# Thirteen tables selected instead of twelve, and the work around them placed anew, in a recommendation kernel on one core

### What is the reference?

```python
e = jnp.stack([tbl_f[ids[:, f]] for f in range(26)], axis=1)   # 512 x 26 x 128
T = concatenate([r_dense[:, None, :], e], axis=1)              # 512 x 27 x 128
Z = einsum('bnd,bmd->bnm', T, T)[:, iu0, iu1]                  # 351 pairs of each sample
h = concatenate([Z, r_dense], axis=1)                          # 512 x 479
h = maximum(h @ W_top1 + b_top1, 0)                            # 479 x 512
h = maximum(h @ W_top2 + b_top2, 0)                            # 512 x 256
y = h @ W_top3                                                 # 256 x 1
```

### What was edited?

A thirteenth table is selected, so 118 chunks instead of 108 and 52 gathers instead of 56. GpSimd splits W_top2 behind its last gather, in place of ScalarE and VectorE. The unused slots of `featT` are cleared in three pieces at the head (one by ScalarE, two by VectorE) instead of at once by VectorE behind the last one-hot. One chunk of the first table is direct instead of three, and the spreads of ids stand before chunks 1 and 4. The warm-up multiplies a tile of zeros, five times instead of three. The pairs of tile 0 come ahead of `pack` 1, the splits of W_top1 and dense come at other places between the products, and the scores of both halves are rows.

```diff
-SELECTED_COUNT = 12
+SELECTED_COUNT = 13
+PAD_COLUMNS = 2 * P * (SLOTS - FEATURES)
-WARM_UP_PRODUCTS = 3
+WARM_UP_PRODUCTS = 5
+SPREAD_AT = 1, 4
-DIRECT = 3
+DIRECT = 1
@@ schedule
-        P0[0], ("weights_in", 0), ("dense_low", 0), row, P0[1], ("weights_in", 1), P0[2], row,
-        P0[3], ("pack", 0), P1[0], P1[1], row,
-        ("pack_act", 0), ("weights_in", 2), P1[2],
-        P1[3], ("pack", 1), ("pairsT", 0),
-        P2[0], ("pack_act", 1), row, P2[1], ("dense", 0), ("pairsT", 1),
-        P2[2], row, ("layer1", 0), row,
+        P0[0], row, P0[1], ("weights_in", 0), P0[2], row, ("dense_low", 0),
+        P0[3], ("pack", 0), P1[0], ("pack_act", 0), row, P1[1], ("weights_in", 1),
+        P1[2], ("pairsT", 0), row,
+        P1[3], ("pack", 1), P2[0], ("pack_act", 1), P2[1], ("dense", 0), ("pairsT", 1),
+        P2[2], ("layer1", 0), row,
@@ tiles and views
+        zeros = sb("zeros", [P, P])
-        y_row = sb("y_row", [1, SAMPLES])
-        y_col = sb("y_col", [P, PAIR_TILES])
+        y_row = sb("y_row", [1, B])
+        def padding(first, end):
+            return featT[:, first:end].rearrange("p t g b s -> p (t g b) s")[:, :, FEATURES:SLOTS]
@@ gpsimd, behind the gathers
+            high, low, parts, first, cols = high_low(LOADS - 1)
+            from_raw = raw[0:parts, (LOADS - 1) % RAW_BUFFERS, first:cols]
+            pool.wait_ge(raw_landed[(LOADS - 1) % RAW_BUFFERS], raw_landed_at(LOADS - 1))
+            pool.wait_ge(chunk_selected, CHUNK0[-1])
+            pool.wait_ge(load_high, LOADS - 1)
+            nc.gpsimd.tensor_copy(high, from_raw).then_inc(load_high, 1)
+            pool.wait_ge(load_high, LOADS)
+            pool.wait_ge(load_low, LOADS - 1)
+            nc.gpsimd.tensor_tensor(low, from_raw, high.bitcast(fp32), ALU.subtract).then_inc(load_low, 1)
@@ scalar, ahead of the first ids_in
+            pad = padding(1, 3)
+            nc.scalar.activation(pad, partition[:].broadcast_to([P, PAD_COLUMNS]).rearrange("p (n s) -> p n s", s=SLOTS - FEATURES),
+                                 ACT.Identity, scale=0.0).then_inc(padding_set, 1)
@@ vector
+            nc.vector.memset(zeros[:], 0.0).then_inc(zeros_set, 1)
             nc.vector.memset(packed[:, :, BIAS_AT:], 0.0).then_inc(packed_set, 1)
...
             nc.vector.tensor_copy(ones_at[:], identity[:, 0:SELECTED_COUNT]).then_inc(ones_ready, 1)
+            nc.vector.memset(padding(0, 1), 0.0).then_inc(padding_set, 1)
...
             nc.vector.tensor_copy(ids_16[:], ids_rows[:]).then_inc(ids_16_ready, 1)
+            nc.vector.memset(padding(3, 4), 0.0).then_inc(padding_set, 1)
...
                     if n == SELECTED_COUNT - 1:
-                        nc.vector.memset(featT[:].rearrange("p t g b s -> p (t g b) s")[:, :, FEATURES:SLOTS], 0.0
-                                         ).then_inc(padding_set, 1)
@@ tensor
-                    pe.wait_ge(identity_ready, 1)
+                    pe.wait_ge(zeros_set, 1)
                     for _ in range(n):
-                        nc.tensor.matmul(rowsT[:, 0, :], identity[:], identity[:], start=True, stop=True)
+                        nc.tensor.matmul(rowsT[:, 0, :], zeros[:], zeros[:], start=True, stop=True)
...
-                        if 1 <= m < SPREAD_FIRST:
-                            spread(m, m)
+                        if m in SPREAD_AT:
+                            table = SPREAD_AT.index(m) + 1
+                            spread(table, table)
...
-                        for o in range(N2):
-                            for t in range(PAIR_TILES):
-                                last = nc.tensor.matmul(score_col[:, t:t + 1], h2T[:, o, P * t:P * (t + 1)],
-                                                        b2_w3[:, 1, o:o + 1], start=(o == 0 and t == 0),
-                                                        stop=(o == N2 - 1 and t == PAIR_TILES - 1))
+                    nc.tensor.matmul(score, b2_w3[:, 1, 0:1], h2T[:, 0, :], start=True, stop=False)
+                    pe.wait_ge(h2_by_dve, n + 1)
+                    nc.tensor.matmul(score, b2_w3[:, 1, 1:2], h2T[:, 1, :], start=False, stop=True)
```

More of the change, by code:

```diff
@@ L230, in build @@
         rows_landed = [sem(f"rows_landed{s}") for s in range(len(GATHERED))]
+        zeros_set = sem("zeros_set")
         identity_zeroed = sem("identity_zeroed")
@@ L308, in build @@
         score = rowsT[0:1, 0:SAMPLES // P, :].rearrange("p f b -> p (f b)")
-        score_col = rowsT[:, 0, 0:PAIR_TILES]
         def table_parts(n, first=0, end=MAX_PLACES):
@@ L358, in _ @@
                              ).then_inc(b2_w3_landed, 16)
[L359 to L363, removed]
+            out_by_pair = out.rearrange("(t b) o -> t o b", b=SAMPLES)
+            for n in range(PAIRS):
+                sp.wait_ge(y_done, n + 1)
+                sp.dma_start(out_by_pair[n], y_row[:, SAMPLES * n:SAMPLES * (n + 1)]).then_inc(stored[n], 16)
             for n in range(PAIRS):
@@ L412, in load_in @@
                     act.wait_ge(chunk_selected, CHUNK0[n - PART_BUFFERS + 1])
-                elif n == LOADS - 1:
-                    act.wait_ge(chunk_selected, CHUNK0[-1])
                 nc.scalar.copy(high, raw[0:parts, n % RAW_BUFFERS, first:cols]).then_inc(load_high, 1)
@@ L490, in _ @@
                     act.wait_ge(y_summed, n + 1)
-                    nc.scalar.copy(*((y_col[:], score_col) if n == 0 else (y_row[:], score))).then_inc(y_done, 1)
+                    nc.scalar.copy(y_row[:, SAMPLES * n:SAMPLES * (n + 1)], score).then_inc(y_done, 1)
         @block.vector
@@ L498, in load_in @@
                     dve.wait_ge(chunk_selected, CHUNK0[n - PART_BUFFERS + 1])
-                elif n == LOADS - 1:
-                    dve.wait_ge(chunk_selected, CHUNK0[-1])
                 dve.wait_ge(load_high, n + 1)
@@ L660, in _ @@
                         pe.wait_ge(dense_copied, 1)
-                        pe.wait_ge(padding_set, 1)
+                        pe.wait_ge(padding_set, 3)
                         pe.wait_ge(ids_rel_done, SELECTED_COUNT)
@@ L750, in _ @@
                     pe.wait_ge(h2_by_act, n + 1)
-                    if n == 0:
-                        pe.wait_ge(h2_by_dve, 1)
-                        for o in range(N2):
-                            for t in range(PAIR_TILES):
-                                last = nc.tensor.matmul(score_col[:, t:t + 1], h2T[:, o, P * t:P * (t + 1)],
-                                                        b2_w3[:, 1, o:o + 1], start=(o == 0 and t == 0),
-                                                        stop=(o == N2 - 1 and t == PAIR_TILES - 1))
[L759 to L764, removed]
+                    nc.tensor.matmul(score, b2_w3[:, 1, 0:1], h2T[:, 0, :], start=True, stop=False)
+                    pe.wait_ge(h2_by_dve, n + 1)
+                    nc.tensor.matmul(score, b2_w3[:, 1, 1:2], h2T[:, 1, :], start=False, stop=True
+                                     ).then_inc(y_summed, 1)
 def pair_row(a, b):
```

### What does the profiler show before the change?

The page is one execution under the profiler, slowest core; times in us unless marked ns, Lnnn a source line. Parts: engine busy times, 40 slices in busy tenths (PEclk is TensorE's granted clock), DMA queues, the critical chain, the costliest instruction groups (busy, mean ns, idle before and its releaser), DMA issues.

```text
span 113.7 us, 2587 instructions
## 1 busy us (share of the span) xinstructions
PE 103.8 (91%) x962; PEld 85.9 (76%) x962; DVE 87.7 (77%) x214; ACT 70.4 (62%) x132; POOL 63.7 (56%) x63
## 2 busy tenths in 40 slices
PE   4899999889969999999999998979489999989992
PEld 4345887578757888888888797969379999979970
DVE  3889989599699999999998649999991279861230
ACT  5267663889998395957515389996464277460411
POOL 2778777777787777877877777767710000000000
PEclk9999999999999999999999999999976999999999
DMA  2997999999999998555281122112210000000000
GB/s 77 257 252 157 264 232 243 247 233 247 247 223 242 234 203 249 119 183 173 87 231 46 46 69 52 52 46 52 63 32 0 0 6 0 6 0 0 0 0 0
DMA packets 6687, 13.84 MB, mean 122 GB/s; under 512 B 2466, under 2 KB 3756, under 8 KB 6676
## 3 DMA queue, kind: packets, MB, share of 16 engines
q1 hardware_dynamic: 4740, 9.97, 35.3%
q0 software_dynamic: 1792, 3.67, 13.0%
q10 hardware_dynamic: 144, 0.05, 0.2%
HBM read 13.68 MB, written 0.01 MB: 120 GB/s over the span
## 4 chain that ended last, share of the span: by engine, by line
PE 60%; DVE 13%; ACT 11%; DMA 7%; issue 5%; SPq 2%; POOL 1%; DVEq 0%; POOLq 0%
PE sums L641 15%; PE sums L643 14%; DMA raw<-tbl 7%; PE gram L675 7%; PE sums L716 6%; DVE products L397 4%; PE rowsT L653 3%; ACT table_h L415 3%; PE sums L721 3%; ACT featT L459 2%; PE rowsT L738 2%; ACT w_h L415 2%; PE sums L638 2%; PE mlpT L738 2%; PE rowsT L615 1%
## 5 line engine op out<-in xcount | busy, mean ns | idle before, releaser
L385 POOL DMA_INDIRECT rows<-tbl,idx_sb x56 | 62.9, 1124 | 18.3 <-PE sums L643 8.2
L641 PE MATMUL sums<-onehot,table_h 125*128 125x512 f32 x105 | 42.6, 406 | 1.7 <-DVE onehot L510 1.7
L643 PE MATMUL sums<-onehot,table_l 125*128 125x512 f32 x105 | 41.0, 391 | 0.0
L510 DVE TENSOR_SCALAR onehot<-ids_rel 125x512 fp32r<-125x512 f32 x106 | 38.0, 429 | 0.0
L641 PEld LDWEIGHTS sums<-onehot,table_h 125*128 125x128 f32 x105 | 19.7, 188 | 7.1 <-DVE onehot L510 3.2
L643 PEld LDWEIGHTS sums<-onehot,table_l 125*128 125x128 f32 x105 | 19.8, 188 | 3.9 <-issue 0.2
L447 ACT COPY featT<-sums 128x512 f32<-128x512 f32 (+1 forms) x12 | 12.8, 1068 | 13.4 <-PE sums L643 13.2
L502 DVE TENSOR_TENSOR table_l<-raw,table_h 125x1280 fp32r<-125x1280 f32 (+2 forms) x12 | 15.8, 1318 | 3.5 <-ACT table_h L415 3.1
L675 PE MATMUL gram<-featT 128*64 128x52 f32 x512 | 17.2, 224 | 0.5 <-DVE products L397 0.3
L675 PEld LDWEIGHTS gram<-featT 128*64 128x64 f32 x512 | 16.0, 139 | 2.2 <-issue 1.7
L459 ACT COPY featT<-rowsT 128x512 f32<-128x512 f32 (+1 forms) x16 | 16.0, 1002 | 0.5 <-PE rowsT L653 0.4
(11 more groups left out here) (71 smaller groups left out, 98.4 us busy)
## 6 DMA issues: line engine op xcount, KB each, us to landing
raw<-tbl SPq DMA_DIRECT2D x6, 560.0 KB
raw<-tbl SPq DMA_DIRECT2D x5, 448.0 KB
raw<-w SPq DMA_DIRECT2D x3, 512.0 KB
ids_all<-ids_stored SPq DMA_DIRECT2D x9, 128.0 KB, 7.6
rows<-tbl,idx_sb POOLq DMA_INDIRECT x56, 5.1
raw<-tbl SPq DMA_DIRECT2D x6, 65.0 KB
raw<-tbl SPq DMA_DIRECT2D x1, 280.0 KB
raw<-tbl SPq DMA_DIRECT2D x5, 52.0 KB
```

Of the source, the lines that this page charges most:

```text
L385: pool.indirect_dma_start(rows[:, t % 2, s, :], None, tables[f], bass.IndirectOffsetOnAxis(ap=idx_sb[:, t, f:f + 1], axis=0)).then_inc(row ...
L510: nc.vector.tensor_scalar(onehot[0:SELECT_PARTS, n % ONEHOTS, :], ids_rel[0:SELECT_PARTS, k % IDS_BUFFERS, :], float(c), None, ALU.is_equa ...
L641: nc.tensor.matmul(dst, table_h[0:SELECT_PARTS, n % PART_BUFFERS, c, :], hot, start=(c == 0), stop=False)
L643: nc.tensor.matmul(dst, table_l[0:SELECT_PARTS, n % PART_BUFFERS, c, :], hot, start=False, stop=(c == PLACES[n] - 1)).then_inc(chunk_selec ...
```

### How long did it take before?

| what | value |
|---|---|
| time, median of 3 | 115.7 us |
| profiled execution, its own time / its span | 115.46 us / 113.7 us |
| granted TensorE clock, mean | 0.985 |
| TensorE busy | 103.8 us (91%) |
| VectorE busy | 87.7 us (77%) |
| ScalarE busy | 70.4 us (62%) |
| GpSimd busy (56 gathers) | 63.7 us (56%), last gather issued at 81.86 us |
| DMA share 6 to 12 / 12 to 18 / 18 to 24 us | 0.86 / 1.00 / 1.06 |
| granted clock 75 to 80 / 80 to 90 / 90 to 100 us | 1.00 / 0.83 / 1.00 |
| first pair products / first layer-1 products / layer 2 of the first two tiles | from 64.95 / 85.75 / 98.08 us |

### What was expected?

The prediction took TensorE and VectorE to bound the table stage, DMA the head, and VectorE the middle stage up to the first layer. Terms summed to +0.5 us, taken as -0.7 us with smaller waits: 115.0 us, range 112.7 to 117.2.

### What happened to the run time?

The kernel now needs 3.3% more time.

The changed kernel takes 118.56 us (median of 10 runs, 118.20 to 120.19); the kernel before takes 115.82 us beside it (10 runs). The ratio is 1.033, 95% interval 1.0263 to 1.0397: slower. The profiled execution has a time of 118.63 us and a span of 116.8 us, 3.1 us above the span before.

The account below looks back on a forecast made before the run.

Parts of the forecast that it names:

- The added table: Table stage, where TensorE and VectorE are full: a thirteenth table moves the stage's end by about +5.0 us.
- The head: Start of kernel: one plain chunk instead of three frees its buffer near 8.2 us, -1.5 us; five warm-up products, +0.2 us.
- The middle stage: Behind the tables up to the first layer: VectorE sets the pace, and its relief shortens TensorE's waits.
- the wait and the split: Before the first layer: TensorE's 2.1 us wait for pairs_l closes and W_top2's split leaves the path, together -2.3 us.
- smaller waits: Middle stage: waits shorter than 0.6 us also shrink with VectorE's relief, taking the total from +0.5 to -0.7 us.
- The group of rows fewer in this stage: Middle stage: one group of gathered rows less to process, -0.5 us.
- The clock: First layer: without the wait ahead, the clock holds and twelve matmuls take 1.44 us instead of 2.23, -0.8 us.
- The gathers: Behind the tables: last gathers come only every 1.25 us, and the fourth row group is wanted earlier, +0.8 us.
- The scores: Scores laid out as a row instead of columns, -0.4 us.
- The rival of the prediction: DMA limits the head, a row group's gather wait drops the clock: about 118.3 us; slower as an outcome had 0.16.

### Why was the prediction wrong?

The forecast was 115.0 us, within 2% of before; measured were 118.56 us, slower by 3.3%. The main cause of the slowdown is the thirteenth table: it lengthens a stage in which TensorE has no gap. With the table alone added to the kernel before, two executions took 117.99 and 118.68 us, as much as the whole change. The rest of the change was to win about 6 us, and these runs show no gain from it; with twelve tables and all the rest of the change the kernel took 120.38 us, slower still, mostly by GpSimd's arithmetic stopping VectorE. Two steps failed: the gain of the head, and above all the gain of the middle stage. The profiled executions have it by stages:

| stretch | before | thirteenth table alone | changed |
|---|---|---|---|
| start to the last table's copy | 64.31 us | 68.90 us | 69.61 us |
| to the first pair products | 0.64 us | 0.65 us | 0.64 us |
| first pair products to first layer | 20.80 us | 19.74 us | 19.64 us |
| first layer to layer 2 | 12.33 us | 11.25 us | 11.51 us |
| layer 2 to the end | 15.62 us | 15.56 us | 15.40 us |
| span | 113.7 us | 116.1 us | 116.8 us |

**The added table, forecast at +5.0 us: right.** With the table alone added to the kernel before, the table stage ended 4.59 us later; with the table alone taken from the changed kernel, 4.79 us earlier.

**The head, forecast at -1.5 + 0.2 us: wrong.** One chunk of the first table instead of three was to be multiplied from the unsplit fp32 rows (a plain chunk), so that its buffer comes free for the next transfer earlier. The failed step is "With one plain chunk the buffer comes free near 8.2 us [...] so I count -1.5 us". At thirteen tables the changed head ended the table stage at 69.61 us, the old head at 68.90 us. No gain of 1.5 us is in that, but the sign isn't certain: the same new head ended it at 69.25 and 69.77 us in two other kernels that differ only behind it, the old one at 69.08 us when it was put back into the changed kernel. I priced the hole of the DMA engines and let TensorE off; even the hole was too large, as a share of 0.86 over 6 us leaves 0.84 us below a full share, and 1.2 us below the 1.06 that follows. The transfer was indeed issued earlier (at 9.27 instead of 10.31 us, later than 8.2 because the queue first waited for the stored ids), and ScalarE's wait for raw tables fell from 4.1 to 0.5 us. But TensorE sat idle for 0.75 us behind its one plain chunk, and its next matmuls took 0.43 us each until 13.2 us. In the kernel before they took 0.23 us from 10.3 us on. With three plain chunks back, the stage ended 0.53 us earlier, and the waits for raw tables were back at 3.3 us: in these executions each head loses to one limit what it wins from the other.

**The middle stage, forecast at -2.3 us for the wait and the split and about -1.2 us for smaller waits, less 0.3 us for rows and gathers: the largest miss.** From the first pair products to the first layer it shortened by 1.16 us, and by 1.06 us with the table alone, which had none of the reorder. The step that failed is "with the pairs of tile 0 ahead of pack 1 this wait should close", taken as a gain by itself. TensorE's wait for the low half of the pairs did close. With the table alone it stayed at 1.8 us, and the stretch was as short. In its place TensorE waited for packed pairs, 1.6 us in the changed kernel and 3.1 us in each of two kernels with the same order. Where the 1.16 us come from stands in the chains, at the three steps ahead of the first layer. Before:

```profile
82.87 0.52 PE mlpT L704 x3
83.39 1.31 PE gram L675 x32
84.70 1.05 PE rowsT L653 x4
```

The thirteenth table alone:

```profile
87.11 0.52 PE mlpT L704 x3
87.63 1.07 PE gram L675 x32
88.70 0.59 PE rowsT L653 x4
89.29 1.43 PE sums L716 x12
```

The changed kernel:

```profile
88.30 0.52 PE mlpT L720 x3
88.82 1.07 PE gram L691 x32
89.89 1.63 PE sums L732 x12
```

From the first pair products to the turn of the packed pairs (`mlpT`) the changed kernel took 18.05 us, the kernel before 17.92 us and the table alone 17.56 us. So up to there nothing was won. The 1.16 us are the pair products at the full clock (0.24 us) and the group of rows that the new order puts elsewhere (1.05 us at the lower clock), less 0.13 us. The group of rows fewer in this stage, forecast at -0.5 us, was worth nothing with the table alone: VectorE began its half of the W_top2 split 12.03 us after the first pair products, and 12.06 us before.

The reorder cost about what the split's move to GpSimd won. Four kernels with thirteen tables, one profiled execution of each, give the stretch from the first pair products to the first layer as:

| | split of W_top2 on ScalarE and VectorE | on GpSimd |
|---|---|---|
| old order | 19.74 us | 20.95 us, of which 2.2 us a collision |
| new order | 21.28 us | 19.64 us |

Down the first column, the new order costs 1.54 us; the two kernels differ in the head and the other small parts of the change too, and the clock fell to 0.50 from 82 to 84 us in the second alone. Along the second row, the freed split wins 1.64 us. The two cancel. In the trace the cost of the order is VectorE waiting for ScalarE. The old order has ScalarE's halves of the two W_top1 splits at 71.42 and 73.17 us, early in the stage, and one wait of 1.0 us of VectorE for them. The new one has them at 73.46 and 81.69 us, the second behind a pack, a copy of rows and the product copies, and VectorE stands still 1.0 and 1.1 us ahead of its own halves. I had read TensorE's wait for VectorE as the thing to close and had not walked the new order along ScalarE.

**The clock, forecast at -0.8 us: nearly met (-0.60 us), by luck.** I said that the clock would hold since the wait ahead of it closed. It fell all the same: the changed kernel has a granted clock of 0.50 from 82 to 84 us (the lower level, 1.2 GHz), after TensorE had been busy only 0.99 of the 2 us from 78 and 1.28 of the 2 us from 80. The windows of the changed kernel (us; busy us of TensorE, its weight loads, VectorE, ScalarE and GpSimd with instructions; granted clock; DMA share; GB/s) show it:

```profile
78.00:80.00 2.00, 0.99 (x34) 0.86 (x30) 1.79 (x11) 0.67 (x7) 1.04 (x2) 1.00 0.15 35
80.00:82.00 2.00, 1.28 (x7) 0.92 (x7) 1.57 (x5) 1.94 (x6) 0.00 (x0) 0.85 0.14 37
82.00:84.00 2.00, 2.00 (x36) 1.83 (x36) 1.23 (x1) 1.94 (x5) 1.11 (x1) 0.50 0.00 0
```

It fell under pair products that wait for ScalarE and VectorE anyway, so it cost little; before, it fell under the pair products and rows just ahead of the first layer and under the layer itself, where TensorE is the limit. The twelve matmuls went from 2.23 to 1.63 us, and the stretch from there to layer 2 by 0.82 us, with a group of one table in place of two. It needed no reorder: with the table alone, in the old order, the clock stood at 1.00 throughout that execution and the same matmuls took 1.43 us, although TensorE had been busy only 1.31 and 0.89 of the 2 us from 84 and 86. A wait ahead thus doesn't always bring the fall. With three plain chunks put back, the dip lay on the first layer again (2.86 us for the same twelve matmuls) and the span was 117.7 us. The Trainium skill says in "TensorE: Matmul & The Clock Gate", section "What's actually happening", that the time at which the clock changes varies from run to run of one kernel. The executions here agree: the same head had its plain chunk at 2.04 us in the changed kernel and at 1.10 us in a kernel that differs only behind it.

**The gathers, forecast at +0.8 us: absent.** TensorE has no wait for gathered rows in the changed kernel; the last is issued at 78.40 us, and its group is wanted behind the first layer. **The scores, -0.4 us: too much.** From layer 2 to the end it is 0.22 us less than before, and 0.16 us less than with the table alone.

**The rival of the prediction** (118.3 us, almost only the table's +5.0 stay) has the time right. Its reasons were transfers that stay the limit of the head, where ScalarE waited only 0.5 us for them, a row group that waits for gathers, which didn't happen, and a drop of the clock, which did and cost little.

**What the prediction didn't have at all** is that GpSimd's arithmetic can stop VectorE. The small copies of the changed kernel escape it by 0.12 us, so it is no part of its slowdown. With twelve tables and the rest of the change, or with the changed kernel in the old order, it is the largest single loss: VectorE's small copies from one tile in SBUF to another took 4.33 us (seven of them) and 2.85 us (eight) instead of 0.67 us for eight.

What stays open is why TensorE's matmuls in the head are slow until 13.2 us. Two runs speak against its idle 0.75 us as the cause. With two products of zeros put into that wait, TensorE still stood idle for 1.28 us, and its matmuls took 0.23 us behind it. With the middle stage in the old order and the head unchanged, it stood idle for 0.83 us and was at full speed at 10.8 us. The kernel with the products of zeros took 117.79 us, ratio 1.0204 (1.0143 to 1.0266) against 1.033 (1.0263 to 1.0397), and its four executions had a mean granted clock of 1.00, so something may be won there; these runs don't show by what.

### What carries over to other kernels?

When an engine has no gap in a stage, work added to it is paid nearly in full, and what the change frees elsewhere has to be read off the engine that hands on work in that other stage. Compare a change of many parts with its largest part alone: against the kernel before, the changed kernel's later stages look 2.2 us shorter, and they were as short with the table alone, where the clock didn't fall. Before a reorder is credited with closing a wait, walk the new order along every engine that is in the chain: here ScalarE's half of a split moved about eight microseconds back, and VectorE waited for it. Work moved to GpSimd needs a place in time as much as an engine: ask what VectorE copies while it runs.

### What did the runs show of the hardware?

GpSimd and VectorE stopped each other for the whole of an instruction. A VectorE copy of a few columns, 0.16 us by its median, took 2.31 us while GpSimd subtracted 128x1024 fp32 values (2.36 us, from 85.20 us). VectorE's timeline with twelve tables and the rest of the change:

```profile
85.28 2.31 DVE L418 COPY packed<-narrow 128x11 f32<-128x11 f32 x1
```

In the other direction, GpSimd's cast of 128x1024 took 1.04 us while VectorE transposed and 1.99 us when it began inside a VectorE subtraction of two SBUF tiles. GpSimd's timeline of the changed kernel; VectorE's subtraction ran from 82.76 to 83.99 us:

```profile
82.89 1.99 POOL L399 CAST onehot<-raw 128x1024 fp32r<-128x1024 f32 x1 [3.54 <-ACT w_h L428]
84.97 2.39 POOL L402 TENSOR_TENSOR onehot<-raw,onehot 128x1024 fp32r<-128x1024 f32 x1
```

VectorE's copies out of PSUM (0.38 us) and its transposes (0.55 and 0.64 us) ran beside the second of these without a change in length. The Trainium skill, "SBUF — State Buffer", section "Who interferes with whom", says that the two engines share one pair of ports as an exclusive lock held for a whole instruction, which a VectorE copy in a two-port mode takes, and two SBUF inputs contend for its read side. The traces agree: the small copy and the cast were held, the reads of PSUM and the transposes were not.

In the head the granted clock stands at 1.00 while matmuls of 512 columns take 0.43 us, twice the 0.23 us of later ones. By their length they ran at the lower level, 1.2 GHz; there the clock row of a profile doesn't tell it, and the length of a matmul does.
